# Output projection of the two wide attentions: per head group, in three passes over split operands

### Which function is being tuned?

```python
def _cross_attention(q_in, kv_in, wq, bq, wk, bk, wv, bv, wo, bo, bias_k, bias_v):
    qh = (q_in @ wq + bq).reshape(b, q_len, H, K)
    kh = (kv_in @ wk + bk).reshape(b, t, H, K)
    vh = (kv_in @ wv + bv).reshape(b, t, H, K)
    kh = jnp.concatenate([kh, jnp.broadcast_to(bias_k, (b, 1, H, K))], axis=1)
    vh = jnp.concatenate([vh, jnp.broadcast_to(bias_v, (b, 1, H, K))], axis=1)
    logits = jnp.einsum('bqhk,bthk->bhqt', qh, kh) / scale
    weights = jax.nn.softmax(logits, axis=-1)
    ctx = jnp.einsum('bhqt,bthk->bqhk', weights, vh).reshape(b, q_len, H * K)
    return ctx @ wo + bo
...
x = res + _cross_attention(_layer_norm(x, ln1_scale, ln1_offset), xf_1, wq1, ..., bias_v1)
x = res + _cross_attention(_layer_norm(x, ln2_scale, ln2_offset), xf_2, wq2, ..., bias_v2)
```

### What was edited?

The output weights are split into `wo_hi` and `wo_lo`, and come in four loads. Each unit's heads are split, the high part by ScalarE, the low part by VectorE, and are multiplied in three passes in the next unit, right after its scores, into bank 7, which gathers a pair's four groups. A product with a block of zeros clears the bank first. The bias becomes a 17th row of the own keys' product. The transposes of bank 7 move to bank 0; the value projection takes batch 1 before batch 0; values have one buffer instead of two.

```diff
             def project_v(p, g, u):
-                for b in range(PAIR):
+                for b in (1, 0):
                     pe.wait_ge(qk_ok, u * 4 + 3 + b)
+                    if b == 0 and g == NHG - 1:
+                        pe.wait_ge(hT_raw, min(p + 2, NP) if isinstance(p, int) else p + 2)
+                    elif b == 0 and g == 0:
+                        wait(pe, own_pT_ok, p)
...
-            def project_out(p):
-                pe.wait_ge(own_pT_ok, p + 1)
-                pe.wait_ge(head_ok, (p + 1) * (2 * NHG))
-                for b in range(PAIR):
-                    at = LN[:, b * D:(b + 1) * D]
-                    pe.matmul(at, own_pT[:, b * P:(b + 1) * P], bvo[:, :], start=True, stop=False)
-                    for h in range(H):
-                        mm = pe.matmul(at, headT[:, h, b * P:(b + 1) * P], wo[:, h, :], start=False, stop=(h == H - 1))
-                mm.then_inc(out_ok, 1)
-
-            def constants():
-                pe.wait_ge(head_ok, 2 * (NHG - 1))
-                core.wait_loaded(pe, stage, "wo")
-                pe.wait_ge(dv_step, 3)
-                for h in range(H):
-                    mm = pe.matmul(bank[5][0:H, 0:D], dvz[:, h, :], wo[:, h, :], start=(h == 0), stop=(h == H - 1))
-                mm.then_inc(const_ok, 1)
-                for h in range(H):
-                    mm = pe.matmul(bank[6][:, 0:D], core.col(bv, h).to_broadcast([P, P]), wo[:, h, :],
-                                   start=(h == 0), stop=(h == H - 1))
+            def project_out(p, g, u):
...
+                if g == 0:
+                    pe.matmul(OUT[:, :], blank[:, :], wo_hi[:, 0:PAIR, :], start=True, stop=False)
+                for i in range(HG):
+                    if i % 2 == 0:
+                        pe.wait_ge(head_ok, u * 2 + 1 + i // 2)
+                    for b in range(PAIR):
+                        mm = split_product(pe, OUT[:, b * D:(b + 1) * D], [h[:, i, b * P:(b + 1) * P] for h in (head_hi, head_lo)],
+                                           [w[:, g * HG + i, :] for w in (wo_hi, wo_lo)], False, False)
+                mm.then_inc(head_used, 1)
+                if g == NHG - 1:
+                    pe.wait_ge(own_pT_ok, p + 1)
+                    for b in range(PAIR):
+                        mm = pe.matmul(OUT[:, b * D:(b + 1) * D], own_pT[:, b * P:(b + 1) * P], bvo[:, :], start=False, stop=(b == PAIR - 1))
+                    mm.then_inc(out_ok, 1)
+
+            def constants(g):
+                core.wait_loaded(pe, stage, f"wo{g}")
+                pe.wait_ge(dv_step, 5)
+                for h in range(g * HG, (g + 1) * HG):
+                    mm = pe.matmul(OUT[0:H + 1, 0:D], dvz[:, h, :], wo[:, h, :], start=(h == 0), stop=(h == H - 1))
                 mm.then_inc(const_ok, 1)
...
                     scores(u, g)
+                    if isinstance(u, int) and u == 0:
+                        constants(NHG - 1)
+                    elif g == 0:
+                        project_out(p - 1, NHG - 1, u - 1)
+                    else:
+                        project_out(p, g - 1, u - 1)
...
-                    if g == 0 and not (isinstance(p, int) and p == 0):
-                        project_out(p - 1)
...
                     prob_transpose(u)
+                    if g == NHG - 1:
+                        own_transpose(p)
...
             ln_transpose(0)
+            for g in range(NHG - 1):
+                constants(g)
             project_qk(0, 0, 0)
...
+            def copy_v(u):
+                wait(act, pv_ok, u * 2)
+                for i, b in enumerate((1, 0)):
+                    act.wait_ge(proj_ok, u * 6 + 5 + i)
+                    act.activation(v[:, b, :], bank[b][:, :], ACT.Copy).then_inc(v_ok, 1)
+
+            def heads_hi(u):
+                wait(act, head_used, u)
+                for half in range(2):
+                    act.wait_ge(pv_ok, u * 2 + 1 + half)
+                    act.activation(head_hi[:, half * 2:half * 2 + 2, :], bank[5 + half][:, :].rearrange("p (h t) -> p h t", h=2),
+                                   ACT.Copy).then_inc(head_hi_ok, 1)
...
-            def copy_heads(g, u):
+            def heads_lo(u):
+                wait(dve, head_used, u)
                 for half in range(2):
-                    dve.wait_ge(pv_ok, u * 2 + 1 + half)
-                    h = g * HG + half * 2
-                    dve.tensor_copy(headT[:, h:h + 2, :], bank[5 + half][:, :].rearrange("p (h t) -> p h t", h=2)).then_inc(head_ok, 1)
+                    dve.wait_ge(head_hi_ok, u * 2 + 1 + half)
+                    two = slice(half * 2, half * 2 + 2)
+                    dve.tensor_tensor(head_lo[:, two, :], bank[5 + half][:, :].rearrange("p (h t) -> p h t", h=2), head_hi[:, two, :],
+                                      ALU.subtract).then_inc(head_ok, 1)
```

More of the change, by code:

```diff
@@ L49 @@
 N_COLUMNS = at
-LATE, EARLY, WO, WORK, ARENA = 0, 12288, 24576, 28672, 42496
+LATE, EARLY, WO, WORK, ARENA = 0, 12288, 24576, 28672, 43520
 GROUP = 3 * KC * HG * P
@@ L75 @@
                matrix("row", "row_b2", LATE + 8704, P, D)],
-    "l1_first": [matrix("wo", "L1_xattn_wo1", WO, 2048, D)],
-    "l1_second": [matrix("wo", "L1_xattn_wo2", WO, 2048, D)],
+    "l1_first": [matrix(f"wo{g}", f"L1_xattn_wo1_{g}", WO + g * HG * D, HG * P, D) for g in range(NHG)],
+    "l1_second": [matrix(f"wo{g}", f"L1_xattn_wo2_{g}", WO + g * HG * D, HG * P, D) for g in range(NHG)],
     "l1_mlp": [matrix("w1", "L1_xattn_w_fc1", EARLY, D, 4 * D), matrix("row", "row_b_fc2", EARLY + 2048, P, D),
@@ L243, in __call__, with rounded @@
         raise AssertionError(f"no room for {name}: {size} of {self.free}")
+    def rounded(self, name, shape):
+        before = [r[0] for r in self.free]
+        self(name, shape)
+        return self.core.place_r(name, next(b for b, r in zip(before, self.free) if r[0] != b), shape)
     def split(self, name, shape):
@@ L409, in wide_attention @@
         sem = Signals(core, ctx, f"w{n}_")
-        wo = core.weight(stage, "wo")
+        wo = core.place(WO, [P, H, D])
+        wo_lo = core.place_r(f"w{n}_wo_lo", WO, [P, H, D])
         w_full = [[core.group_weight(EARLY, i, g) for i in range(3)] for g in range(NHG)]
@@ L415, in wide_attention @@
                        for g in range(NHG)] for part, region in (("hi", LATE), ("lo", EARLY)))
+        wo_hi, head_hi, head_lo = (sb.rounded(f"w{n}_{name}", shape) for name, shape in
+                                   (("wo_hi", [P, H, D]), ("head_hi", [P, HG, PT]), ("head_lo", [P, HG, PT])))
+        blank = sb.rounded(f"w{n}_blank", [P, P])
         xn = sb("xn", [P, PAIR, D])
@@ L420, in wide_attention @@
         kT = sb("kT", [P, HG, PAIR, NK])
-        v = sb("v", [P, 2, PAIR, HG * HD])
+        v = sb("v", [P, PAIR, HG * HD])
         prob = sb("prob", [P, PAIR, HG, NK])
         probT = sb("probT", [P, PAIR, HG, P])
-        headT = sb("headT", [P, H, PT])
         top = sb("top", [P, PAIR, HG])
@@ L428, in wide_attention @@
         inv = sb("inv", [P, PAIR, HG])
-        own_p = sb("own_p", [P, PAIR, H])
-        early = sb("early", [P, H * H])
+        own_p = sb("own_p", [P, PAIR, H + 1])
+        early = sb("early", [P, H * (H + 1)])
         dvz = early.rearrange("p (a b) -> p a b", a=H)
-        own_pT = early[0:H, 0:PT]
-        bvo = sb("bvo", [H, D])
-        obias = sb("obias", [P, D])
+        own_pT = early[0:H + 1, 0:PT]
+        bvo = sb("bvo", [H + 1, D])
         bank = core.bank
-        LN = bank[7]
+        OUT = bank[7]
         CHUNKS = [(2, [(0, 3), (1, 3)], (slice(0, PAIR), 3)), (3, [(0, i) for i in range(3)], (0, slice(0, 3))),
@@ L449, in of_chunk @@
             return t[:, b, h]
-        row_in = sem("row_in")
+        row_in, blank_ok = sem("row_in"), sem("blank_ok")
         root, rstep = sem("root"), sem("rstep")
@@ L463, in wide_attention @@
         dv_step, const_ok, const_copied = sem("dv_step"), sem("const_ok"), sem("const_copied")
+        wo_hi_ok, wo_ok, head_hi_ok, head_used = sem("wo_hi_ok"), sem("wo_ok"), sem("head_hi_ok"), sem("head_used")
         res_ok, stat = sem("res_ok"), sem("stat")
@@ L474, in _ @@
             core.load(sp, stage)
-            sp.dma_start(obias, core.dram[f"row_bo{n}"]).then_inc(row_in, DMA)
+            sp.wait_ge(dv_step, 1)
+            sp.dma_start(bvo[H:H + 1, :], core.dram[f"row_bo{n}"][0:1, :]).then_inc(row_in, DMA)
             with sp.Fori(1, NP - 1) as p:
@@ L478, in _, with next_out @@
             body(NP - 1)
+            def next_out(g):
+                sp.wait_ge(head_used, (NP - 1) * NHG + g + 1)
+                core.load_one(sp, "l1_second", f"wo{g}")
             for g in range(NHG):
@@ L482, in _ @@
                 if n == 1:
+                    if g == NHG - 1:
+                        next_out(0)
                     core.load_group(sp, "l1_second", g)
+                    if g == NHG - 1:
+                        for i in range(1, NHG):
+                            next_out(i)
                 else:
```

(130 more changed lines are left out.)

### Where does the old version spend its time?

How to read it: one execution, slowest core, us unless ns; L and a number is a source line. 1 busy time by engine, 2 the same in 40 slices (tenths; PEclk the granted TensorE clock), 3 DMA queues, 4 the chain that set the end, 5 groups by cost and what they waited for, 6 DMA issues and landing times. The chain is left out here.

```text
span 2253.5 us, 39872 instructions
## 1 busy us (share of the span) xinstructions
PE 2019.7 (90%) x15208; PEld 1742.2 (77%) x15208; DVE 1287.4 (57%) x2589; ACT 1011.6 (45%) x2788; POOL 506.6 (22%) x351
## 2 busy tenths in 40 slices
PE   5987897898999999999799999999979896789875
PEld 4765665898899999998689999999969885566653
DVE  5885886236365554564455545654432364788873
ACT  3774777545233333343333333433336432466653
POOL 3553553544000000000220000000005423233320
PEclk9998999899999999999899999999989997899986
DMA  4001000400000000002100000000120000000000
GB/s 160 1 2 34 16 11 5 146 1 8 6 6 5 5 0 5 5 33 85 45 5 6 0 5 5 5 5 0 45 67 1 5 29 6 1 6 10 6 10 10
DMA packets 34071, 45.15 MB, mean 20 GB/s; under 512 B 2112, under 2 KB 26016, under 8 KB 33696
## 3 DMA queue, kind: packets, MB, share of 16 engines
q1 hardware_dynamic: 33952, 43.52, 5.7%
HBM read 33.02 MB, written 2.10 MB: 16 GB/s over the span
## 5 line engine op out<-in xcount | busy, mean ns | idle before, releaser
L693 ACT ACTIVATE arena<-banks 128x512 f32<-128x512 f32 x128 | 72.8, 595 | 418.3 <-PE banks L574 415.6
L686 ACT ACTIVATE arena<-banks,arena 128x129 f32<-128x129 f32 x512 | 180.4, 373 | 135.3 <-DVE arena L737 135.3
L606 PE MATMUL banks<-arena 128*128 128x256 f32 x1024 | 231.0, 384 | 0.0
L362 DVE TENSOR_TENSOR x_new<-x,banks 128x512 f32<-128x512 f32 x32 | 22.0, 688 | 365.5 <-PE banks L606 236.5
L501 POOL TENSOR_TENSOR w_hT_lo<-arena,w_hT_hi 128x512 fp32r<-128x512 f32 x16 | 21.2, 1326 | 904.9 <-ACT w_hT_hi L661 904.9
L606 PEld LDWEIGHTS banks<-arena 128*128 128x128 f32 x1024 | 192.9, 191 | 36.1 <-issue 10.9
L756 DVE COPY arena<-banks 128x512 f32<-128x512 f32 x128 | 88.5, 692 | 210.7 <-PE banks L584 210.7
L928 POOL TENSOR_TENSOR arena<-arena 128x1024 f32<-128x1024 f32 x64 | 150.3, 2373 | 137.0 <-DVE arena L1187 137.0
L1121 ACT ACTIVATE arena<-arena 128x128 f32<-128x128 f32 x512 | 162.5, 394 | 3.6 <-DVE arena L1196 3.4
L116 PE MATMUL banks<-w_hT_lo,w_hi 128*128 128x256 f32 x512 | 151.6, 296 | 6.8 <-POOL w_hT_lo L501 6.8
L116 PE MATMUL banks<-w_kv_lo,w_hi 128*128 128x256 f32 x512 | 145.2, 284 | 3.8 <-DVE arena L723 3.8
(11 more groups left out here) (290 smaller groups left out, 5437.3 us busy)
## 6 DMA issues: line engine op xcount, KB each, us to landing
arena<-ctx_t SPq DMA_DIRECT2D x32, 256.0 KB, 2.5
arena<-in_L_xattn_wq SPq DMA_DIRECT2D x8, 512.0 KB, 4.1
arena<-in_L_xattn_wk SPq DMA_DIRECT2D x8, 512.0 KB, 5.6
arena<-in_L_xattn_wv SPq DMA_DIRECT2D x8, 512.0 KB, 7.3
arena<-in_L_xattn_wo SPq DMA_DIRECT2D x2, 2048.0 KB, 13.3
x<-in_x SPq DMA_DIRECT2D x4, 512.0 KB, 5.5
arena<-in_L_xattn_w SPq DMA_DIRECT2D x2, 1024.0 KB, 11.3
ctx_t<-in_ctx_t SPq DMA_DIRECT2D x1, 2048.0 KB, 12.5
```

The costliest lines, as they stand in the source:

```text
L606: mm = pe.matmul(at, headT[:, h, b * P:(b + 1) * P], wo[:, h, :], start=False, stop=(h == H - 1))
L686: done = act.activation(prob[:, b, i, :], score_tile(c, j), ACT.Exp, scale=SCALE, bias=shift[:, b, i:i + 1], accum_out=total[:, b, i:i + 1])
```

### How fast was the old version?

| | |
|---|---|
| time before, median of 3 runs | 2256.22 us (2255.29 to 2257.32) |
| profiled execution: its own time, and span of its profile | 2255.22 us, 2253.5 us |
| TensorE (PE) busy over the span | 2019.7 us, 90% |
| VectorE (DVE), ScalarE (ACT), GpSimd (POOL) busy | 1287.4, 1011.6, 506.6 us |
| first wide attention, 495 to 1100 us: PE, DVE, ACT busy | 577.56, 311.08, 204.12 us |
| second wide attention, 1100 to 1690 us: PE, DVE, ACT busy | 571.14, 299.34, 200.42 us |
| one pair, 1000.00 to 1067.60 us: PE, DVE, ACT busy | 64.47, 33.31, 22.06 us |
| granted TensorE clock in these three stretches, share of full speed | 0.98, 0.98, 0.99 |

### What was predicted before the run?

The prediction took TensorE to bound the kernel in the two wide attentions. Output products 35, constants 12, softmax wait 6, less 3 for the longer path and 15 for the new order: 35 us less, 2222 us, range 2204 to 2240.

### Did it help?

Run time went down by 2.4%.

The kernel after takes 2201.74 us (median of 4 runs, 2199.13 to 2204.45) against 2255.76 us of the kernel before in the same set: a ratio of 0.9762, with a 95% interval of 0.9745 to 0.9779.

A forecast was written before the change was run, and what follows sets the result against it.

The forecast's parts named there:

- TensorE bounds the wide attentions, and 96 passes at 0.12 us replace a projection of 15.37 us a pair: Wide attentions' output projection: split passes and extras take 13.2 us a pair, saving 2.2 us in 16 pairs, 35 us.
- the forecast's 2.2 us of products: Output projection of each pair: 15.37 us in plain f32 becomes 13.2 us with zeroing, bias, own-key products and type changes.
- four waits of 0.25 us: Value projection: its first product waits for the last key eviction, about 0.25 us in each of some 62 units.
- The new order of the value projection brings back 15 us: Value projection in the wide stages: new waiting for the last key eviction in some 62 units loses 15 us.
- The constants hold TensorE for 15 us a stage, half of it goes, and the first projections come about 5 us later: Stage constants: the broadcast product goes, 5.3 us move to the start; with weight splitting, some 6 us a stage saved.
- The added splitting of the weights costs about 2 us a stage: Each wide stage: more splitting of weights costs about 2 us, counted within the constants' saving of some 6 us.
- the terms sum to 3: First pairs of both wide stages together: the prediction's terms put on this part give 3 us less.
- In each stage's last pair a group's projection fills 3 us of softmax wait, and 2 or 3 us of that are lost again: Last pair of each stage: filling the softmax wait saves about 3 us each, 6 in all; 2 or 3 come back.
- The longer path: End of the stages: the longer path to the final heads gives 2 or 3 us back.
- the terms sum to 20: Last scores to last residual, both wide stages together: the prediction's terms put on this part give 20 us less.

### Why the prediction missed the time

The wide attentions are two stages of eight pairs of batches, and a pair is four units of four heads. The kernel became 54 us faster (2255.76 to 2201.74 us), 52.2 us of it in these two stages. The largest single cause is that an output product in three passes of f32r costs TensorE less than one in plain f32: with plain f32 put back into the changed schedule the kernel took 2230.58 us, 28.8 us more, 32.2 us in the two wide stages. The bias folded into the own keys' product saved 15.4 us alone on the kernel before, 16.0 us in the stages; the new order of the value projection alone cost 14.6 us, 12.2 us in the stages. If these parts add up, 52.2 - 32.2 - 16.0 + 12.2 = 16.2 us are left for the rest of the new schedule, which was not run alone: products moved into waits at the start, in the first pair and at the end of each stage. That the products cost less and the order costs a wait was forecast, and so was the direction; the gain was forecast too small, 35 us for 54 (2256.22 less 35 is 2221, where the forecast has 2222). What it had too small lies in the first pair and at the end of each stage.

- *TensorE bounds the wide attentions, and 96 passes at 0.12 us replace a projection of 15.37 us a pair.* Right. A group's 24 passes took 2.95 us in the trace after. The steady pairs went from 68.46 to 67.27 us, 1.2 us each, which is the forecast's 2.2 us of products less four waits of 0.25 us; with plain f32 put back they took 69.57 us. That it fits so well is partly luck: the products alone gave 2.3 us where 15.37 - 1.25 - 11.5 = 2.6 was put, and all that came on top (zeroing product, changes of type, waits) cost 1.1 where 1.4 was put. The Trainium skill (FP8 and Floating Point Precision, "TensorE Precision Notes") says that true f32 takes four passes. The trace comes near it: 0.44 us a plain product of 256 columns against 0.12 us a pass of f32r, 3.7 times as much.
- *The new order of the value projection brings back 15 us.* Right in the main: in the kernel before, that order alone cost 14.6 us. In the stages it was 12.2 us; a steady pair grew by 0.66 us, in three of its four units, where four waits of 0.25 us had been put.
- *The constants hold TensorE for 15 us a stage, half of it goes, and the first projections come about 5 us later.* Right: folding alone took 7.4 us from each stage's constants, and the first scores came 4.1 us later. The moved part took 6.97 us where 5.3 were put, at a granted clock of 0.75; but the first projection of before had waited 3.42 us for GpSimd's splitting of the rows, and the moved products stand in that wait.
- *The added splitting of the weights costs about 2 us a stage.* Wrong, and of the wrong sign; this is the first step that failed. In the first pair before, the second and third units took 14.13 and 14.60 us where steady ones take 13.22 and 13.40: TensorE waited 0.94 and 0.98 us for late query evictions while the weights were split. After, the second to fourth units of the first pair took 16.67, 16.57 and 16.58 us and steady ones 16.60, 16.39 and 16.67: the moved products fill those waits, though more splitting is done. The waits went with the new schedule, not with the cheaper products or the smaller constants: with plain f32 put back these units took 17.25, 17.01 and 17.17 us and steady ones 17.19, 16.95 and 17.24, while with the bias folded in alone the second and third units kept 14.14 and 14.59 us. The first pairs of the two stages gave 9.3 us together where the terms sum to 3.
- *In each stage's last pair a group's projection fills 3 us of softmax wait, and 2 or 3 us of that are lost again.* The mechanism is right, the size was not; this is the second step. The longer path is there about as put: after, the first stage's last transposes begin 4.82 us behind its last scores, before 4.18, and the last group waits 0.65 us for the low part of the heads. But from a stage's last scores to its last residual 28.4 us went in the two stages, where the terms sum to 20. Left out was the clock. Before, after a wait of 2.23 us and two shorter ones, TensorE ran in the last projection at a lower clock: the stretch from 1067.5 to 1077.5 us has a granted clock of 0.54, most of it at 1.2 of 2.4 GHz. Filling that wait in the kernel before with products whose result is not used shortened the two stages' ends by 3.9 and 2.2 us. The total of that run did not follow (2253.64 against 2253.93 us): in its profiled execution the rest of the kernel took 4.4 us more, and why is open. After, the moved group stands in that wait, and the ends run at a granted clock of 1.00. The other 2 us were not isolated; the transposes of the own keys' weights and the copy behind them, 1.3 us a stage ahead of the last projection before, stand beside the softmax after.

The second unit of the first stage and the wait of the third, in the timeline of PE before: a unit runs from its scores (L566) to the next unit's,

```profile
538.30 1.95 PE L566 MATMUL banks<-arena 128*128 128x129 f32 x16
544.06 0.36 PE L116 MATMUL banks<-w_kv_lo,w_hi 128*128 128x256 f32 x1 [0.94 <-DVE arena L723]
552.43 1.95 PE L566 MATMUL banks<-arena 128*128 128x129 f32 x16
558.23 0.36 PE L116 MATMUL banks<-w_kv_lo,w_hi 128*128 128x256 f32 x1 [0.98 <-DVE arena L723]
```

and the second unit after, where no wait is noted between the two:

```profile
546.45 1.95 PE L597 MATMUL banks<-arena 128*128 128x129 f32 x16
563.12 1.95 PE L597 MATMUL banks<-arena 128*128 128x129 f32 x16
```

The granted clock at the first stage's end, from the windows of before,

```profile
1047.00:1061.03 14.03, 14.00 (x109) 13.24 (x108) 8.44 (x22) 5.30 (x20) 0.00 (x0) 1.00 0.36 119
1061.03:1067.50 6.47, 3.54 (x26) 2.71 (x24) 4.60 (x15) 3.77 (x18) 0.00 (x0) 0.92 0.72 230
1067.50:1077.50 10.00, 8.95 (x30) 7.12 (x31) 1.70 (x3) 1.81 (x3) 0.00 (x0) 0.54 0.01 2
```

of the kernel before with the wait filled, from the last scores to the last residual,

```profile
1059.41:1084.70 25.29, 23.20 (x130) 19.27 (x128) 6.30 (x18) 5.58 (x20) 0.00 (x0) 1.00 0.19 59
```

and of after, the same stretch:

```profile
1050.48:1064.62 14.14, 12.59 (x96) 11.08 (x94) 7.09 (x19) 8.36 (x25) 0.00 (x0) 1.00 0.65 221
```

TensorE is busy for only 3.54 of 6.47 us in the second window, and its clock falls in the third, where the work is. The last row has the whole end in 14.14 us: one group's projection in the softmax wait, and only the last group and the own keys' products behind it.

### What carries over to other kernels?

Where an engine bounds a loop, add up its work by the distance between starts: here each part of that sum was right to 0.3 us a steady turn. The error lay in the first and the last turns, where work that is moved either fills a wait or makes one. Look there for waits that are already in the profile, and for the granted clock behind each: 2.2 us of products put into a wait of TensorE took 3.9 us off one stage's end and 2.2 off the other's in the trace here, though not off the total. Before an operation is reordered, look at which eviction its first product waits for: one swapped loop cost 14.6 us here.

### What did the runs show of the hardware?

A tiny operation of VectorE took ten times as long while GpSimd worked on the same memory. In the timelines of DVE and POOL before, in the second unit of the first stage:

```profile
539.56 0.74 DVE L737 TENSOR_SCALAR arena<-arena 128x2 f32<-128x2 f32 x1
540.21 0.55 DVE L734 TENSOR_REDUCE arena<-banks 128x3 f32<-128x387 f32 x1
540.80 1.86 DVE L737 TENSOR_SCALAR arena<-arena 128x3 f32<-128x3 f32 x1
542.57 0.55 DVE L734 TENSOR_REDUCE arena<-banks 128x3 f32<-128x387 f32 x1
543.15 0.17 DVE L737 TENSOR_SCALAR arena<-arena 128x3 f32<-128x3 f32 x1
...
535.57 7.05 POOL L493 TENSOR_TENSOR w_lo<-arena,w_hi 128x1024 fp32r<-128x1024 f32 x3 [14.08 <-ACT w_hi L670]
```

GpSimd's three subtractions end at 542.62, about 2.35 us each. The scaling of two and three numbers a partition took 0.74 and 1.86 us and ended where the second and the third of them end, and 0.17 us once they were over; the reduction from PSUM kept its 0.55 us. The query evictions (L723) stand behind these on VectorE, and TensorE waited 0.94 us for one (544.06, in the rows above): so the splitting of weights reached TensorE in the first pairs. The Trainium skill (SBUF — State Buffer, "SBUF: two separate sides") says that VectorE and GpSimd share a pair of ports: a GpSimd operation, or a VectorE operation in a mode that uses two ports, holds the pair for its whole length if it starts first, and the other blocks. The trace agrees in that the scalings end with GpSimd's operations; that they ran in such a mode is not shown. With the larger slack between scores and projections after, the same two operations were stretched to 2.12 and 1.86 us in that unit, and TensorE lost nothing by it that its units' lengths show.
